# 1024-token attention: the value product taken two key tiles at a time, in every second step

**Profiler page.** The page is one execution under the profiler, slowest core; times in us unless marked ns, Lnnn a source line. Parts: engine busy times, 40 slices in busy tenths (PEclk is TensorE's granted clock), DMA queues, the critical chain, the costliest instruction groups (busy, mean ns, idle before and its releaser), DMA issues. The chain is left out here.

```text
span 5497.5 us, 131212 instructions
## 1 busy us (share of the span) xinstructions
PE 5032.1 (92%) x46382; PEld 3088.9 (56%) x46382; DVE 4340.5 (79%) x6776; ACT 4068.0 (74%) x6972; POOL 817.3 (15%) x447
## 2 busy tenths in 40 slices
PE   3898888988899999999999999999999999999963
PEld 1555555555456555555555555556555555555642
DVE  5787878877688888888888888888888888888843
ACT  0566666665688888888888888888888888888864
POOL 1232332323011111111111111011111111111100
PEclk9999999999899999999999999999999999999986
DMA  6554455544111111111111111111111111111148
GB/s 218 124 131 125 125 130 129 133 124 104 50 44 45 37 40 46 40 42 40 46 40 41 40 46 34 43 43 47 34 41 45 43 39 40 46 41 41 36 204 363
DMA packets 213743, 423.40 MB, mean 77 GB/s; under 512 B 58800, under 2 KB 126896, under 8 KB 210352
## 3 DMA queue, kind: packets, MB, share of 16 engines
q1 hardware_dynamic: 195632, 359.84, 23.8%
q10 hardware_dynamic: 16400, 28.38, 1.4%
q0 software_dynamic: 1008, 25.69, 1.1%
HBM read 131.14 MB, written 77.07 MB: 38 GB/s over the span
## 5 line engine op out<-in xcount | busy, mean ns | idle before, releaser
L1132 DVE CUSTOM_DVE_ANT_0 g_score<-g_s_ps,gbias 128x1024 f32<-128x1024 f32 x1568 | 1920.5, 1225 | 510.4 <-PE g_s_ps L982 398.4
L1085 ACT ACTIVATE g_probs<-g_score,row_min 128x1024 f32<-128x1024 f32 x1568 | 1799.2, 1147 | 267.3 <-DVE row_min L1132 264.3
L966 PEld LDWEIGHTS g_t_ps<-ident,g_probs 128*128 128x128 f32 x12544 | 1456.4, 141 | 458.7 <-issue 317.3
L966 PE MATMUL g_t_ps<-ident,g_probs 128*128 128x128 f32 x12544 | 1632.9, 273 | 2.0 <-ACT g_probs_t L1076 1.3
L1144 DVE COPY g_probs_t<-g_t_ps 128x512 f32<-128x512 f32 x1568 | 1075.6, 686 | 111.7 <-PE g_t_ps L966 109.4
L1076 ACT ACTIVATE g_probs_t<-g_t_ps 128x512 f32<-128x512 f32 x1568 | 931.9, 594 | 258.4 <-PE g_t_ps L966 245.7
L982 PE MATMUL g_s_ps<-g_kstack,g_qstack 128*128 128x512 f16 x3136 | 954.1, 386 | 69.9 <-issue 59.5
L1007 PE MATMUL g_o_ps<-g_probs_t,g_vals 128*32 128x256 f32 x12544 | 1004.5, 392 | 4.9
L982 PEld LDWEIGHTS g_s_ps<-g_kstack,g_qstack 128*128 128x128 f16 x3136 | 178.9, 97 | 718.0 <-issue 601.0
L1169 POOL TENSOR_SCALAR inv_wide<-g_row_inv 128x512 f32<-128x512 f32 x98 | 146.5, 1495 | 1813.9 <-DVE g_row_inv L1154 1813.9
L1007 PEld LDWEIGHTS g_o_ps<-g_probs_t,g_vals 128*32 128x32 f32 x12544 | 249.3, 108 | 272.0 <-issue 270.0
(11 more groups left out here) (139 smaller groups left out, 5645.2 us busy)
## 6 DMA issues: line engine op xcount, KB each, us to landing
stack<-parts SPq DMA_DIRECT2D x1024, 98.0 KB
chunk<-in_x SPq DMA_DIRECT2D x49, 512.0 KB, 8.2
strip<-in_x SPq DMA_DIRECT2D x32, 784.0 KB, 4.2
net<-done_strip SPq DMA_DIRECT2D x32, 784.0 KB, 3.6
tokens<-net SPq DMA_DIRECT2D x49, 512.0 KB, 4.0
g_kstack<-g_kh SPq DMA_DIRECT2D x392, 64.0 KB, 2.0
g_kstack<-g_kl SPq DMA_DIRECT2D x392, 64.0 KB, 2.0
g_qstack<-g_qh SPq DMA_DIRECT2D x392, 64.0 KB, 2.0
```

What stands on the lines that cost most here:

```text
L966: mm = t.transpose(t_ps[:, k, m * P:(m + 1) * P], probs[:, b, at:at + P], c["ident"][:, :])
L1085: a.activation(probs[:, b, :], score[:, b, :], ACT.Exp, bias=row_min[:, b:b + 1], scale=-1.0, accum_out=row_sum[:, p, s:s + 1]).then_inc(e ...
L1132: v_.tensor_tensor_reduce(score[:, b, :], s_ps[:, b, :], c["gbias"][:, h, at:at + GW, :].rearrange("p r c -> p (r c)"), 1.0, 3.0e38, ALU.a ...
```

**Starting point.**

- median of 3 runs: 5498.41 us
- span of the profiled execution: 5497.5 us
- TensorE matmul busy: 5032.1 us (92%)
- VectorE busy: 4340.5 us (79%)
- ScalarE busy: 4068.0 us (74%)
- in 1375 to 5200 us: TensorE, VectorE, ScalarE busy: 3733.85, 3165.27, 3126.80 of 3825 us
- granted TensorE clock in that stretch: 0.99
- `att_raw` copies, two in a window: nine from 2420.0 to 2734.8 us
- longest waits of TensorE in 3300 to 3700 us: 5.6 us in 2 waits, before scores

**Computes.**

```python
def mha(x, qkv_w, proj_w, proj_b, rel_table, rel_idx):      # 4 heads of 32
    qkv = (x @ qkv_w.T).reshape(B, N, 3, NUM_HEAD, hd).transpose(2, 0, 3, 1, 4)
    q, k, v = (qkv[0], qkv[1], qkv[2])
    attn = jnp.einsum('bhnd,bhmd->bhnm', q, k) * hd ** 0.5
    bias = rel_table[rel_idx.reshape(-1)].reshape(N, N, NUM_HEAD).transpose(2, 0, 1)
    attn = jax.nn.softmax(attn + bias[None], axis=-1)
    out = jnp.einsum('bhnm,bhmd->bhnd', attn, v).transpose(0, 2, 1, 3).reshape(B, N, D)
    return out @ proj_w.T + proj_b

def tblock(x, ...):
    net = layernorm(mha(x, ...) + x, ln_g, ln_b)
    return (net @ fc1_w.T + fc1_b) @ fc2_w.T + fc2_b + net
```

**Modification.** In every second step the value product takes two key tiles one after the other, 16 recorded matmuls instead of 8, and none in the steps between. Sixteen of the 18 linear products move to the steps without a value product; one `w` and one `r` product stay in a step that has one. SyncE's queue puts the copies of `q` ahead of the second store. No arithmetic is added or left out.

```diff
-GRID_TURNS = [("var", 0, -1, 0), ("y", 0, -1, 0), ("w", 0, 1, 0), ("w", 1, 1, 0), ("k", 0, 1, 0),
+GRID_TURNS = [("var", 0, -1, 0), ("w", 0, 1, 0), ("y", 0, -1, 0), ("w", 1, 1, 0), ("k", 0, 1, 0),
               ("k", 1, 1, 0), ("r", 1, -1, 0), ("pj", 1, -1, 0), ("cz", 1, -1, 0), ("q", 0, 1, 0),
-              ("var", 1, -1, 0), ("y", 1, -1, 0), ("q", 1, 1, 0), ("v", 0, 1, 0), ("v", 1, 1, 0),
-              ("r", 0, 0, 0), ("pj", 0, 0, 0), ("cz", 0, 0, 0)]
-
-TURN_STEPS = [1, 2, 3, 4, 6, 9, 10, 12, 14, 17, 18, 19, 20, 21, 24, 26, 27, 31]
+              ("q", 1, 1, 0), ("var", 1, -1, 0), ("y", 1, -1, 0), ("v", 0, 1, 0), ("r", 0, 0, 0),
+              ("pj", 0, 0, 0), ("v", 1, 1, 0), ("cz", 0, 0, 0)]
+
+TURN_STEPS = [1, 2, 3, 5, 7, 9, 11, 13, 15, 17, 19, 21, 23, 25, 26, 27, 29, 31]
+KT_RUN = 2
...
-                if there(w - 1, NWIN):
-                    store(w - 1, 1)
                 if there(w + 1, NWIN):
                     sp.wait_ge(taken["q"], count(w + 1, 1))
                     restack(sp, qstack[1 - p], qh, ql, slice(0, GT), Q_COPIES, q_stacked)
+                if there(w - 1, NWIN):
+                    store(w - 1, 1)
...
-                    step = value_step(w, s)
+                    step = value_step(w, s) if (s - LAG) % KT_RUN == 0 else None
...
-                        for h in range(NH):
-                            mm = t.matmul(o_ps[HD * h:HD * (h + 1), col:col + QG * P],
-                                          vals[pv][:, kt, HD * h:HD * (h + 1)], probs_t[g % 2][:, h, kt, :],
-                                          start=(kt == 0), stop=(kt == QT - 1))
-                        if kt == QT - 1:
+                        for kt in range(first, first + KT_RUN):
+                            for h in range(NH):
+                                mm = t.matmul(o_ps[HD * h:HD * (h + 1), col:col + QG * P],
+                                              vals[pv][:, kt, HD * h:HD * (h + 1)], probs_t[g % 2][:, h, kt, :],
+                                              start=(kt == 0), stop=(kt == QT - 1))
+                        if first + KT_RUN == QT:
                             mm.then_inc(group_done, 1)
```

More of the change, by code:

```diff
@@ L991, in body @@
                         turn_half(v, u, 1, b)
-                    step = value_step(w, s)
+                    step = value_step(w, s) if (s - LAG) % KT_RUN == 0 else None
                     if step:
-                        v, g, kt = step
+                        v, g, first = step
                         pv = p if s >= LAG else 1 - p
                         col = (g % 2) * QG * P
-                        if kt == 0:
+                        if first == 0:
                             last = v * UNITS + (g + 1) * GROUP
```

**Outcome.** Change in run time: +1.9%.

The changed kernel took 5603.43 us (median of 4 runs, 5601.77 to 5604.06) against 5495.47 us before (median of 4), a ratio of 1.0194 with a 95% interval of 1.0179 to 1.0208. It is 108 us slower; 5380 us, 115 us faster, had been forecast.

What follows compares the result with a forecast made beforehand. TensorE was taken to bound the grid stage back to back. Removed value visits would free 140 to 180 us, less 50 us for late readers: about 115 us saved, giving 5380 us, between 5315 and 5445 us.

Steps and rivals of the forecast that it cites:

- TensorE bounds the grid stage: Grid stage: TensorE runs back to back; 32 steps of 1.98 us plus some 15 us of products make the 78.7 us window.
- a removed visit to the value product: TensorE, grid stage: each removed visit frees 0.18 to 0.23 us; 16 a window over 49 windows give 140 to 180 us.
- the term for what comes back because the readers are late: Transposes wait for VectorE's copy; k and q steps may lose 0.3 us each, others less; 1 us a window, 50 us.
- strongest way to end slower: VectorE's long steps stall nearly every step pair by 0.3 us, 4.8 us a window against 3.2 freed; about 5575 us.
- A product's read on VectorE: VectorE in a step with a product: read estimated at 0.55 us, within 2.46 us of work including scores and copy.
- the rivals: Experiments' alternatives to late readers: the doubled value run holds back scores, or the new product order costs time; no chances given.

**Why the prediction was wrong.**

**The main cause.** Within a step TensorE makes scores, a linear product, transposes, value product, in that order. The value run of one step and the product of the next therefore lie in the same gap between two sets of transposes. The change put the doubled run and the product into the same gap, every time: from transposes to transposes it is 0.97 + 1.00 + 0.44 + 0.86 = 3.27 us, and in the other gap 0.87 + 0.44 = 1.31 us, where before a gap was 1.98 us without a product and 2.41 to 2.87 us with one. Each half of the transposes has one PSUM bank, and the readers, which work in a fixed order, must read the product and copy the bank out within the short gap. They can't: the transposes wait. Moving the products by one step, so that product and doubled run lie in different gaps (2.17 and 2.41 us), took the time from 5603.43 to 5449.63 us, with the same work and the same doubled runs. Leaving TensorE alone and letting the readers copy before they read the product took it to 5508.41 us.

**Point by point.**

- That TensorE bounds the grid stage of the kernel before nearly back to back was right: 1.73 us of a window of 78.91 us is waiting, and the products take 13.8 us of it, not some 15. That a removed visit to the value product frees time was right too, and sized a little low: forecast were 0.18 to 0.23 us a visit, and it is 0.24 us. The second key tile follows in 0.43 us (a run takes 1.00 us for 0.57) where the single visit cost 0.57, and entering a run costs 0.10 us (transposes 0.97 us for 0.87). That is 3.84 us a window, 188 us in all. The Trainium skill, TensorEngine Tiling (Array Packing), section Key Properties, says that a change of the tiling mode drains TensorE. The trace agrees in so far as each visit costs those 0.10 us and another 0.14 us within the run (0.57 us for 0.43); that they are the price of a drain no row shows.
- The step that failed is the term for what comes back because the readers are late, "I take off 1 us a window, 50 us". It measured 6.36 us a window, 312 us (in four windows of the trace; less the 188 us freed that makes 124 us, and the kernel lost 108). The reasoning compared the length of a step on TensorE, some 2.2 us, with VectorE's work in it, 2.46 us, and charged mainly `k` and `q`, with 0.3 us each. The length of the step was not the limit; the gap of 1.31 us between transposes was. The four steps behind `k` and `q` lost 2.33 us, but all sixteen steps with a doubled run lost time, from 0.06 us after a `cz` to 0.89 us after a `var`, where ScalarE has two operations (0.69 and 0.63 us) ahead of its copy.
- The prediction's strongest way to end slower, VectorE's long steps stalling nearly every pair of steps by 0.3 us, for about 5575 us, was the case that came true, with some 0.4 us in place of 0.3 (6.90 us over sixteen steps, of which some 0.5 us are waits for the copy of the output) and with ScalarE as well as VectorE. Any slower outcome had been given a chance of 0.06.
- A product's read on VectorE, estimated at 0.55 us without a row for it, takes 0.69 us in the trace, and ScalarE's read of `w` 1.12 us. With 1.22 us for a score and 0.69 for a copy that is 2.6 us in a step with a read.

**What the rivals are worth.** The doubled runs are not the loss in themselves: with the products in the other gap the normal pair of steps runs without a wait, 4.58 us. Nor is the new order of the products: with that order and single value runs the kernel took 5500.53 us, 0.9998 of before. With the doubled runs alone and the products spread as before it took 5496.66 us, 0.9988 of before: the visits' 3.84 us a window are saved there too, but 5.83 us come on top: 2.02 us in five of the six gaps of 1.31 us that are left, 1.07 us at the window's end, and among the rest waits for the copy of the output and for the products' bank. The timeline of the changed kernel shows the cause; these are lines of ScalarE and TensorE around one `var` (start, duration, engine, line, work, and in brackets the idle time before and what ended it):

```profile
3398.22 0.69 ACT L1050 ACTIVATE g_lnv<-g_m_ps,eps 128x512 f32<-128x512 f32 x1 [0.65 <-PE g_m_ps L953]
3398.94 0.63 ACT L1054 ACTIVATE g_rstd<-g_lnv 128x512 f32<-128x512 f32 x1
3399.48 0.58 ACT L1079 ACTIVATE g_probs_t<-g_t_ps 128x512 f32<-128x512 f32 x1
3400.20 1.06 PE L967 MATMUL g_t_ps<-ident,g_probs 128*128 128x128 f32 x8 [0.71 <-ACT g_probs_t L1079]
```

ScalarE waits for the product, spends 1.26 us, from 3398.22 to 3399.48, on its reading and the exponential behind it, and only then copies the transposes whose bank TensorE waits for. The Trainium skill, Perfetto Trace Analysis, section Optimization Strategy, says that a gap which repeats on the engine that should be saturated can mean that SBUF or PSUM does not suffice for the next tile. The trace agrees as far as it goes: some gap stands in each of the sixteen pairs of steps, and for the most part it is a wait until a bank of the transposes is copied out. A second bank for each half of them was not tried.

**What stays open.** The best arrangement measured, with product and doubled run in different gaps, gained 1.0%, about 52 us, of the 188 us freed. Its remaining 4.67 us a window are told from the trace alone and were not tested: 1.42 us at the end of a window, which the kernel before has too and whose cause is open, 1.70 us where a value run waits for the copy of the output, and the rest around `var`, `w` and `v`. The two remedies, other gaps and copies first, were not tried together.

**What to carry to other kernels.**

Where an engine hands work through a single buffer, look at the distance from one use of that buffer to the next, not at the length of a step: two pieces of work that stand in different steps of the program may lie in the same gap. Grouping work to save switches makes the gaps uneven, so put what else there is to place into the gap that lost its work. And on an engine that reads several things in a fixed order, the copy that frees the buffer goes first, if its own input is ready; here that brought back 95 of the 108 us lost, and made new waits for what was then read later.

**What the runs showed of the hardware.**

A visit of TensorE to matmuls with 32 output rows, four heads side by side, between matmuls with 128, costs about 0.24 us more than the same matmuls behind a run of their own kind: 0.10 us on the way in (from the transposes to the next start 0.97 us, for 0.87 where no such run follows), and 0.14 us in the run, 0.57 us for the first eight recorded matmuls and 0.43 us for eight more behind them. The weight loads of such a run start with its first matmul and not ahead of it, after 0.17 us in which no weights are loaded. The timeline of weight loads (PEld) and matmuls (PE) of the kernel after:

```profile
3398.79 0.21 PEld L983 LDWEIGHTS g_s_ps<-g_kstack,g_qstack 128*128 128x128 f16 x2
3398.90 0.59 PE L983 MATMUL g_s_ps<-g_kstack,g_qstack 128*128 128x512 f16 x2
...
3401.20 0.59 PEld L1010 LDWEIGHTS g_o_ps<-g_probs_t,g_vals 128*32 128x32 f32 x16 [0.17 <-issue]
3401.20 1.07 PE L1010 MATMUL g_o_ps<-g_probs_t,g_vals 128*32 128x256 f32 x16
3402.20 0.11 PEld L983 LDWEIGHTS g_s_ps<-g_kstack,g_qstack 128*128 128x128 f16 x2 [0.41 <-issue]
3402.20 0.60 PE L983 MATMUL g_s_ps<-g_kstack,g_qstack 128*128 128x512 f16 x2
```

The loads for scores that follow transposes start 0.11 us ahead of their matmuls (3398.79 and 3398.90); those for scores that follow a value run start only with them (3402.20).
